# Softmax row sums taken from the exponentials of the first scores pass

**Profile.** The page is one execution under the profiler, slowest core; times in us unless marked ns, Lnnn a source line. Parts: engine busy times, 40 slices in busy tenths (PEclk is TensorE's granted clock), DMA queues, the critical chain, the costliest instruction groups (busy, mean ns, idle before and its releaser), DMA issues.

```text
span 776.4 us, 17717 instructions
## 1 busy us (share of the span) xinstructions
PE 751.3 (97%) x5970; PEld 641.2 (83%) x5970; DVE 587.2 (76%) x1011; ACT 517.6 (67%) x870; POOL 366.0 (47%) x366
## 2 busy tenths in 40 slices
PE   3899999999999999999999999999999999999997
PEld 3788898888888888888888889888888988888874
DVE  7567787877879687777968788786887878778675
ACT  4594857668586766867667585776758577685831
POOL 6636445444545454455454445544544455445401
PEclk9789999999999999999999999999999999999999
DMA  7350422324131342513224152322414133240320
GB/s 251 96 123 30 120 58 83 74 69 122 56 95 42 90 101 65 126 56 87 50 75 116 56 128 63 82 55 69 122 56 113 56 91 69 69 122 30 73 67 28
DMA packets 33285, 64.68 MB, mean 83 GB/s; under 512 B 7009, under 2 KB 8689, under 8 KB 31217
## 3 DMA queue, kind: packets, MB, share of 16 engines
q1 hardware_dynamic: 33264, 64.41, 30.5%
HBM read 21.90 MB, written 8.40 MB: 39 GB/s over the span
## 4 chain that ended last, share of the span: by engine, by line
PE 93%; DVE 3%; DMA 1%; issue 1%; ACT 1%; POOL 1%; SPq 1%; POOLq 0%; ACTq 0%; DVEq 0%
PE C L878 24%; PE D L878 23%; PE E L878 11%; PE ST L1033 8%; PE PV L1057 7%; PE ST L998 5%; PE D L998 3%; PE PV L1067 3%; PE PV L931 2%; PE D L887 2%; PE C L956 2%; PE PV L1012 1%; DVE mx L773 1%; DMA xin<-x 1%; DMA qst<-qst 0%
## 5 line engine op out<-in xcount | busy, mean ns | idle before, releaser
L416 POOL TENSOR_TENSOR pts<-pt 128x256 f32<-128x256 f32 x240 | 174.9, 742 | 217.0 <-ACT pt L513 142.8
L513 ACT ACTIVATE pt<-ST 128x512 f32<-128x512 f32 x248 | 138.9, 587 | 105.8 <-PE ST L1033 105.8
L729 DVE RECIPROCAL rec<-PV 128x256 f32<-128x256 f32 x62 | 109.0, 1758 | 25.8 <-PE PV L1067 22.2
L773 DVE TENSOR_REDUCE mx<-ST 128x2 f32<-128x512 f32 x160 | 106.7, 683 | 12.6 <-PE ST L998 10.7
L878 PE MATMUL C<-wv,cs 128*128 128x512 f32 x384 | 109.2, 395 | 0.0
L878 PE MATMUL D<-cs,wk 128*128 128x256 f32 x768 | 102.6, 283 | 0.0
L878 PE MATMUL D<-xs,wq 128*128 128x256 f32 x768 | 100.8, 281 | 0.0
L878 PE MATMUL E<-wo,os_ 128*128 128x512 f32 x360 | 99.7, 399 | 0.2 <-DVE res L793 0.2
L878 PEld LDWEIGHTS D<-cs,wk 128*128 128x128 f32 x768 | 96.6, 191 | 0.3
L1033 PE MATMUL ST<-qst,kst 99*128 99x256 f32 x496 | 96.5, 292 | 0.0
L878 PEld LDWEIGHTS D<-xs,wq 128*128 128x128 f32 x768 | 95.0, 188 | 0.0
(11 more groups left out here) (119 smaller groups left out, 1187.0 us busy)
## 6 DMA issues: line engine op xcount, KB each, us to landing
cin<-ctx SPq DMA_DIRECT2D x16, 512.0 KB, 3.5
xin<-x SPq DMA_DIRECT2D x16, 512.0 KB, 4.4
kst<-ks SPq DMA_DIRECT2D x128, 64.0 KB
kst<-kst SPq DMA_DIRECT2D x32, 256.0 KB
qst<-gp SPq DMA_DIRECT2D x128, 64.0 KB
qst<-qst SPq DMA_DIRECT2D x32, 256.0 KB
out<-res SPq DMA_DIRECT2D x15, 512.0 KB, 3.0
pt<-wkT SPq DMA_DIRECT2D x1, 1024.0 KB, 7.3
```

The lines of the kernel that those rows point to most:

```text
L416: pool.tensor_tensor(pts[:, k % 4, :], pt[:, k % 8, 0:C], pt[:, k % 8, C:2 * C], ALU.add).then_inc(pts_done[0], 1)
L513: act.activation(pt[:, k % 8, :], TB[k % len(TB)][:, :], ACT.Exp, scale=SCALE).then_inc(exp_done[0], 1)
L729: dve.reciprocal(rec[:, :], src[:, C:2 * C]).then_inc(rec_done[0], 1)
L773: dve.tensor_reduce(mx[:, :, n], SB[n][:, :].rearrange("p (a s) -> p a s", a=2), AX.X, ALU.max).then_inc(max_done[0], 1)
```

**Starting point.**

| what | value |
|---|---|
| measured time, median of 3 runs | 779.59 us (777.86 to 780.05) |
| span of the profiled execution | 776.4 us |
| TensorE busy | 751.3 us, 97% |
| VectorE busy | 587.2 us, 76% |
| ScalarE busy | 517.6 us, 67% |
| GpSimd busy | 366.0 us, 47% |
| TensorE's share of the chain that ended last | 93% |
| mean granted TensorE clock | 0.985 |

**Task.**

```python
# hidden_states (16, 256, 512) is the first layer's x; audio_kv is ctx_2048 (16, 256, 512); 16 heads of 32
a = layer_norm(audio_kv, ln_gamma, ln_beta)
Q, K, V = heads(hidden_states @ Wq.T), heads(a @ Wk.T), heads(a @ Wv.T)
scores = jnp.einsum('bhtd,bhsd->bhts', Q, K) * 32 ** -0.5
scores = jnp.where(mask, scores, -jnp.inf)
attn = jax.nn.softmax(scores, axis=-1)
out = jnp.einsum('bhts,bhsd->bhtd', attn, V)          # then heads put side by side
return hidden_states + jnp.tanh(gate) * (out @ Wo.T)
```

**Patch.** Each head of the first scores pass is now read twice: by VectorE for the negated maximum, and then by ScalarE, which writes exp(score − max) back to the PSUM bank and adds up each row, in two instructions of 128x256. A bank comes free after the sums and no longer after the maximum. The logarithms of the sums are subtracted from the negated maxima, and that shift enters the second pass through the rows that held the maxima; the exponentials of the second pass are then already normalised. The ones-matmuls, GpSimd's additions of half tiles, the reciprocal and the product are gone; the attention product goes straight from PSUM to its high part (ScalarE) and low part (VectorE). With it, the scale 1/sqrt(32) moves into Q; ScalarE's 32-partition copies of K and Q into the stacked tiles become DMAs; the layer norm and the scaling of its transpose move from ScalarE to VectorE, and `x_high` from ScalarE to GpSimd; ScalarE's `c_high` (the high part of the next sample's context, which the phi and g products wait for) now stands behind the first eight heads' sums.

```diff
-            def low_rows(s, half, dst, low, row, done):
-                after_plain(sp, done, s, half + 1)
+            def rows_in(half, dst, part, row):
                 d = dst[:, :, :].rearrange("p (f j g) t -> p f j g t", f=2, j=4)
                 for j in range(4):
                     sp.dma_start(d[row:row + DH, half, j, :, :].bitcast(F32),
-                                 low[DH * j:DH * j + DH, 2 * half:2 * half + 2, :].bitcast(F32)
+                                 part[DH * j:DH * j + DH, 2 * half:2 * half + 2, :].bitcast(F32)
                                  ).then_inc(half_in[half][0], 16)
-            def high_again(s, half, dst, row, moved):
-                after_plain(sp, moved[half], s, 4)
-                sp.dma_start(dst[row:row + DH, 8 * half:8 * half + 8, :].bitcast(F32),
-                             dst[0:DH, 8 * half:8 * half + 8, :].bitcast(F32)).then_inc(half_in[half][0], 16)
-            def stack_k(s, half):
+            def mask_in(s, half):
...
+            def stack_k(s, half):
+                after_plain(sp, KH_done, s, half + 1)
+                for row in (0, DH):
+                    rows_in(half, kst, ks[:, 0, :, :], row)
+                after_plain(sp, KL_done, s, half + 1)
+                rows_in(half, kst, ks[:, 1, :, :], 2 * DH)
             def stack_q(s, half):
-                low_rows(s, half, qst, qs[:, 1, :, :], DH, QL_done)
-                high_again(s, half, qst, 2 * DH, q_moved)
+                after_plain(sp, QH_done, s, half + 1)
+                for row in (0, 2 * DH):
+                    rows_in(half, qst, qs[:, 0, :, :], row)
+                after_plain(sp, QL_done, s, half + 1)
+                rows_in(half, qst, qs[:, 1, :, :], DH)
...
+            def shift_rows(s, half):
+                for a, done in enumerate((mH_done, mL_done)):
+                    after_plain(sp, done, s, half + 1)
+                    sp.dma_start(qst[R_M + a:R_M + a + 1, 8 * half:8 * half + 8, :].bitcast(F32),
+                                 mrow[:, a, :].bitcast(F32)).then_inc(mrow_in[0], 16)
...
+            def x_high(s):
+                after(pool, x_in, s, 16)
+                after(pool, Q_full, s, 0)
+                flat = xin[:, :, :].rearrange("p k n -> p (k n)")
+                pool.tensor_tensor(xs[:, 0, :], flat, zero[:, :].to_broadcast([P, KC * N]),
+                                   ALU.add).then_inc(xH_done[0], 1)
...
-                else:
...
                 if pb is not None:
                     make_rstd(pb)
+                    x_high(pb)
+                    x_low(pb)
                     c_low(pb)
...
+            def a_high(s, i):
+                after(act, a32_done, s, 2 * i + 2)
+                after(act, pg_full, s, 2)
+                act.activation(aT[:, 0, 2 * i:2 * i + 2, :], a32[:, 2 * i:2 * i + 2, :], ACT.Copy
+                               ).then_inc(aH_done[0], 1)
...
+            act.preload_act_table_set("natural_log_exp_and_others")
...
-                    act.activation(pt[:, k % 8, :], TB[k % len(TB)][:, :], ACT.Exp, scale=SCALE).then_inc(exp_done[0], 1)
+                    act.activation(pt[:, k % 8, :], TB[k % len(TB)][:, :], ACT.Exp).then_inc(exp_done[0], 1)
...
+                def exp_sums(n):
+                    after(act, max_done, nb, n + 1)
+                    for t in range(2):
+                        half_bank = SB[n][:, t * C:(t + 1) * C]
+                        last = act.activation(half_bank, half_bank, ACT.Exp, bias=nmx[:, t, n:n + 1],
+                                              accum_out=esum[:, t, n:n + 1])
+                    last.then_inc(sum_done[0], 1)
+                def log_sums(half):
+                    after(act, sum_done, nb, 8 * half + 8)
+                    after(act, nlse_done, nb, half)
+                    act.activation(lsum[:, :, 8 * half:8 * half + 8], esum[:, :, 8 * half:8 * half + 8],
+                                   ACT.Ln).then_inc(ln_done[0], 1)
+                def out_high(i):
+                    after(act, O_full, cb, 0)
+                    after(act, PV_full, cb, 2 * i + 2)
+                    src = (PV if nb is not None or i == 0 else EB)[:, :].rearrange("p (a t) -> p a t", a=2)
+                    act.activation(os_[:, 0, 2 * i:2 * i + 2, :], src, ACT.Copy).then_inc(oH_done[0], 1)
...
-                    if projects:
-                        k_move(0, k - 8)
+                    if attends and k == 10:
+                        out_high(0)
                 if projects:
                     q_high(0)
-                    q_move(0, 0)
...
+                for k in range(12, 16):
+                    exp(k)
                 if projects:
                     q_high(1)
-                    for j in range(4):
-                        k_move(1, j)
-                    for j in range(4):
-                        q_move(1, j)
-                if pb is not None and cb is None:
+                if attends:
+                    out_high(1)
+                if projects:
+                    for n in range(8):
+                        exp_sums(n)
+                        if n == 3:
+                            values(0)
+                    log_sums(0)
+                    values(1)
+                if pb is not None:
                     c_high(pb)
                 if projects:
-                    values(0)
-                if pb is not None and cb is not None:
-                    c_high(pb)
-                if projects:
-                    values(1)
+                    for n in range(8, 14):
+                        exp_sums(n)
                 if pb is not None:
                     if cb is None:
                         cut_high(3)
-                    x_high(pb)
-                    normalise(pb)
-                    a_transposed_out(pb, cb)
+                    a_high(pb, 0)
+                if projects:
+                    exp_sums(14)
+                if pb is not None:
+                    a_high(pb, 1)
+                if projects:
+                    exp_sums(15)
+                    log_sums(1)
+                if pb is not None:
...
+            def normalise(s):
+                after(dve, aT_full, s, 0)
+                after(dve, nmean_done, s, 1)
+                after(dve, rstd_done, s, 1)
+                for k in range(KC):
+                    dve.tensor_scalar(xhat[:, k, :], cin[:, k, :], nmean[:, k:k + 1], rstd[:, k:k + 1],
+                                      ALU.add, ALU.mult).then_inc(xhat_done[0], 1)
...
+            def a_out(s, i):
+                after(dve, aT_full, s, i + 1)
+                after(dve, aL_done, s, 0)
+                for d in (2 * i, 2 * i + 1):
+                    dve.tensor_scalar(a32[:, d, :], DB[i][:, (d % 2) * C:(d % 2) * C + C], vec[:, V_LG + d:V_LG + d + 1],
+                                      vec[:, V_LB + d:V_LB + d + 1], ALU.mult, ALU.add).then_inc(a32_done[0], 1)
...
-                def attended(g):
...
+                def out_low(i):
+                    after(dve, oH_done, cb, i + 1)
+                    src = (PV if nb is not None or i == 0 else EB)[:, :].rearrange("p (a t) -> p a t", a=2)
+                    dve.tensor_tensor(os_[:, 1, 2 * i:2 * i + 2, :], src, os_[:, 0, 2 * i:2 * i + 2, :].bitcast(F32),
+                                      ALU.subtract).then_inc(oL_done[0], 1)
+                def shifts(s, half):
+                    after(dve, ln_done, s, half + 1)
+                    after(dve, max_done, s, 8 * half + 8)
+                    part = slice(8 * half, 8 * half + 8)
+                    dve.tensor_tensor(nlse[:, :, part], nmx[:, :, part], lsum[:, :, part],
+                                      ALU.subtract).then_inc(nlse_done[0], 1)
+                def shift_rows(s, half):
+                    after(dve, mT_full, s, half + 1)
+                    after(dve, mrow_in, s, 32 * half)
+                    dve.tensor_copy(mrow[:, 0, :], PV[0:H // 2, 0:C]).then_inc(mH_done[0], 1)
+                    after(dve, mH_done, s, half + 1)
+                    dve.tensor_tensor(mrow[:, 1, :], PV[0:H // 2, 0:C], mrow[:, 0, :].bitcast(F32),
+                                      ALU.subtract).then_inc(mL_done[0], 1)
...
+                if cb is not None:
+                    shifts(cb, 1)
+                    shift_rows(cb, 1)
+                if nb is not None:
...
-                    dve.tensor_reduce(mx[:, :, n], SB[n][:, :].rearrange("p (a s) -> p a s", a=2),
...
+                    dve.tensor_reduce(nmx[:, :, n], SB[n][:, :].rearrange("p (a s) -> p a s", a=2),
+                                      AX.X, ALU.max, negate=True).then_inc(max_done[0], 1)
...
                 if attends:
-                    attended(1)
+                    out_low(0)
                 if projects:
                     q_low(0)
                 if pb is not None:
                     stats(pb)
-                if attends:
-                    attended(2)
                 if projects:
                     q_low(1)
```

(147 more changed lines are left out.)

42 lines of the change are left out of this document (removed).

**After the run.** Change in run time: +32.2%.

The changed kernel took 1029.88 us (median of 4 runs, 1028.10 to 1032.48) and the kernel before 779.82 us beside it: a ratio of 1.3216, 95% interval 1.3183 to 1.3249, 250 us slower. The forecast was 838 us, between 800 and 872.

What follows compares the result with a forecast made beforehand. TensorE, busy 97% of the span, was taken to bound the kernel. A 5.8 us wait less 1.29 us of removed groups gave about 4.5 us a turn; fourteen turns add 63, two give back 3: 838 us, range 800 to 872.

Steps and rivals of the forecast that it cites:

- The step that failed: First scores pass: TensorE now needs ScalarE there, so the added work makes TensorE wait and moves the turn by 5.8 us.
- the wait of the phi product: Phi, started at 424.8 us before, waits for ScalarE until near 428.2 and GpSimd's low part until near 430.6: 5.8 us.
- The mechanism that the forecast did price: Copy, low part, layer norm, maximum, eight heads' summed exponentials (8.9 us) and context parts delay phi; about 4.5 us a turn net.
- no shorter: Phi product to third transposed score: 12 us before, expected no shorter, since maxima, sums, copies and shift rows alternate between ScalarE and VectorE.
- the other three ones groups: Ones-matmul groups of 0.43 us leave TensorE's chain in four attends a turn; three of them are netted as 1.29 us.
- fourteen turns: Turns that each grow by about 4.5 us, adding 63 us in all.
- the last ones: The two last turns, which give back about 3 us.

**Why the prediction was right in its direction and wrong in its size.**

**The main cause is one that the sum left out.** The change replaced ScalarE's 32-partition copies of K and Q into the stacked tiles by DMAs of 64 KB, 48 a turn on SyncE's single queue where there had been 20 (16 of 64 KB and 4 of 256 KB). Each holds the queue for 0.59 us and 0.04 us pass between two, so with the mask rows and one load of `x` a turn has 32.1 us of issue. The issue can't start before the transposed scores have freed the stacked tiles, and the first scores pass can't go on before it has ended, so it stands in a loop with 26.4 us of computation and 2.0 us to landing: 60.7 us a turn against 45.85 us before. That part of the change alone, put into the kernel before, took 987.6 us, 207.6 us more, without any of the new exponentials. With the same bytes in 36 DMAs a turn the changed kernel took 932.5 us and not 1029.9.

**The step that failed** is the one that says where the added cost falls: what is added "falls into the first scores pass, where TensorE now needs ScalarE". The sum built on it prices only the wait of the phi product (a first-layer projection of the next sample) for ScalarE and its neighbours, 5.8 us a turn and 4.5 us net. The DMAs that replace ScalarE's copies have no term in it, neither a price nor a queue, and no reason is given for that. Both were to be had before: the trace showed 0.585 us for each such DMA and 2.46 us for four in a row, and at that rate 48 of them take 29.5 us, two thirds of a turn. That the DMA engines were busy only 30% of the span said nothing, since the queue was the limit and not the transport; they are at 29.8% after as well.

The Trainium skill, in "DMA: Bandwidth & Descriptors" (Issuing engines are not separate DMA queues), says that issuing from several engines saves only the sequencer's time to initiate a DMA, "which is usually small relative to the DMA itself". That there is such time to save agrees here: with K's DMAs issued by GpSimd the kernel took 972.8 us, 57 us less. That it is small doesn't hold for this kernel, where 0.59 us of issue is paid 48 times in series and 2.03 us of landing once a turn.

**The mechanism that the forecast did price is real, and second.** With 32 of the 48 DMAs left out the kernel took 905.3 us, 125 us more than before, and its chain is the one that the forecast described: attention output, low part, layer norm, maxima, summed exponentials, the context's high and low parts, and only then the phi product. The forecast had 4.5 us a turn for this; in that run a turn takes 53.3 us, so it costs 7.5 us. Here is where the terms went, by the three stretches of a turn:

- From the end of the attention product to the phi product the forecast had 17.0 us, against 11.2 before; it took 15.7 (541.56 to 557.25). The sums were shorter than forecast, about 0.46 us each in place of 0.556, the layer norm longer (1.09 us an instruction in place of 0.68).
- From the phi product to the third transposed score the forecast kept the 12 us of before; it took 15.0 us (503.94 to 518.97). This was the mis-sized term, and "no shorter" was the wrong bound to put into a sum. Part of it is the clock: the first twelve phi matmuls took 2.90 us after the wait, at a granted clock of 0.50, where the kernel before has 1.43 us at 1.00.
- From there to the end of the next attention product the forecast took off the other three ones groups, 1.29 us. They are gone, but the stretch took 22.6 us and 22.7 before (436.73 to 459.45): its chain, all TensorE before, now also goes through VectorE's shift (519.50) and ScalarE's high part of `x` (529.23). So the gain bought nothing.

**The two costs don't add.** The DMAs alone cost 208 us; all the rest with the 16 remaining DMAs 125 us; both together 250 us, since SyncE's issue covers a part of ScalarE's chain. That fits with what halving the sums brought: 62 us without the 32 DMAs and 17 us with them.

**Not all of it lies in the turns that were counted.** The forecast counts fourteen turns, takes off about 3 us for the last ones and has nothing for the first. (These terms give 839.6 us from the measured 779.6, not 838.) From the second sample's first mask row to the sixteenth's (76.67 to 719.48 us before, 105.47 to 959.00 after) fourteen turns grew by 211 us; the stretch ahead of them, which fills the pipeline, grew by 29 us and the one behind them by 11. With the 32 DMAs left out the turns grew by 105 us and the filling by 23, and the end gave back 2. No run looked into the filling.

**Still open.** With 32 DMAs and half of the sums left out the kernel is still 64 us slower than before (843.4 us). Its chain has VectorE at 18%, with maxima, layer norm and the transposes' scaling in turn with TensorE, but no run took these apart. No run had the whole change with ScalarE's copies put back.

**What to carry to other kernels.**

When a change replaces an engine's work by DMAs, count the issues on each queue, multiply by the issue time of that kind of DMA in the trace, and see whether the sum fits between the event that frees the destination and the first reader; bytes and the DMA engines' busy share answer another question. Removing work from a bound engine pays nothing if the replacement lengthens a loop around that engine, so walk the whole turn, DMA queues included, and not only the stage that the change is about. If a tail looks "no shorter than before", give it an upper value as well.

**What the runs showed of the hardware that was not expected.**

- **Issue time per DMA doesn't follow the bytes:** 0.392 us for 512 KB over 128 partitions, 0.51 to 0.53 us for 256 KB and 0.59 us for 64 KB from 32 partitions, 0.638 us for 8 KB into one partition, all on SyncE in the kernel before.
- **The read of the sum is hidden:** an exponential of 128x256 takes 0.45 us and the read of its accumulator 0.205 us, but the next exponential starts before the read has ended. In the run without the 32 DMAs, exponentials of a stretch without waits start at 501.33, 501.78, 502.23 and 502.67, 0.45 us apart. No run has the same exponential without a sum.
- **TensorE's clock is lower in the turns in which it waits.** The windows of one turn each, of the kernel before, of the run without the 32 DMAs, and of the changed kernel (stretch: length, busy us of TensorE, its weight loads, VectorE, ScalarE and GpSimd, granted clock, DMA share, GB/s):

```profile
388.60:434.10 45.50, 45.50 (x371) 38.98 (x370) 35.41 (x62) 31.60 (x54) 22.17 (x23) 1.00 0.31 82
```

```profile
500.38:553.68 53.30, 48.01 (x339) 40.20 (x339) 31.45 (x63) 33.16 (x98) 9.91 (x6) 0.94 0.17 50
```

```profile
507.32:567.98 60.66, 48.50 (x339) 40.53 (x340) 32.47 (x62) 33.83 (x97) 9.85 (x6) 0.92 0.30 79
```

TensorE has 32 matmul records fewer in a turn than before, and is still busy longer. In the run without the 32 DMAs, twelve phi matmuls after an idle stretch of 3.64 us took 2.90 us, twice the 1.43 us of the kernel before: the granted clock of those 2.90 us is 0.50, the lower of the clock's two levels, 1.2 in place of 2.4 GHz.
